# Experts of graph layer 2 in pairs, with eight messages per pair, in a fused graph, attention and mixture-of-experts kernel

**Trace summary.** One profiled execution on the slowest core, in us unless ns is written; L12 is line 12 of the kernel. 1 busy time (PEld: TensorE's weight loads), 2 busy tenths in 40 slices (PEclk: granted clock), 3 DMA queues, 4 the chain that ended last, 5 costly groups with the idle time before them and its releaser, 6 DMA issues.

```text
span 4290.6 us, 89964 instructions
## 1 busy us (share of the span) xinstructions
PE 3795.8 (88%) x27204; PEld 3077.1 (72%) x27205; DVE 2535.7 (59%) x8946; ACT 1196.4 (28%) x3161; POOL 3077.6 (72%) x3315
## 2 busy tenths in 40 slices
PE   5968888787887888888888999999999999999999
PEld 4855555565655655665557888888888888888888
DVE  8855555555555545555555666666666666666664
ACT  2521011101101111010013444444444444444444
POOL 3347777777777777777776777777777777777773
PEclk9989999989999899889998999999999999999999
DMA  4154444444444444444443444444443444443442
GB/s 155 51 192 127 133 125 131 132 127 133 131 127 133 131 126 135 127 130 133 125 130 102 119 119 116 118 119 116 118 120 115 119 118 116 119 119 115 120 118 63
DMA packets 269256, 525.71 MB, mean 123 GB/s; under 512 B 62088, under 2 KB 168080, under 8 KB 269200
## 3 DMA queue, kind: packets, MB, share of 16 engines
q0 software_dynamic: 150144, 410.19, 33.6%
q1 hardware_dynamic: 119056, 114.93, 8.1%
HBM read 471.66 MB, written 53.22 MB: 122 GB/s over the span
## 4 chain that ended last, share of the span: by engine, by line
PE 57%; DMA 15%; DVE 8%; POOL 7%; issue 7%; ACT 4%; SPq 1%; DVEq 1%; ACTq 0%; POOLq 0%
PE bank L1320 56%; DMA gs<-h_d,src_row 15%; POOL gs L571 7%; ACT L732 1%; PE bank L1342 1%; ACT bank L732 1%; DVE ss L1098 1%; DVE w L1222 1%; DVE rstd L752 1%; ACT w L735 1%; DVE rstd L751 1%; DVE rstd L753 1%; DVE st L760 1%; DVEq L1098 0%; DVE u L1258 0%
## 5 line engine op out<-in xcount | busy, mean ns | idle before, releaser
L571 POOL DMA_INDIRECT gs<-h_d,src_row x3126 | 2994.2, 958 | 996.3 <-issue 544.3
L1320 PE MATMUL bank<-gs,ss 128*128 128x256 f32 x7028 | 1915.8, 405 | 297.9 <-DMA gs<-h_d,src_row 291.2
L1320 PEld LDWEIGHTS bank<-gs,ss 128*128 128x128 f32 x7028 | 1280.7, 197 | 724.5 <-DMA gs<-h_d,src_row 541.6
L1098 DVE TENSOR_SCALAR ss<-iw,dst_all,ew_all 128x128 f32<-128x128 f32 x3514 | 986.6, 355 | 649.7 <-PE bank L1320 620.5
L732 ACT ACTIVATE bank<-bank,eb1c 128x128 f32<-128x128 f32 x1616 | 450.3, 341 | 630.6 <-PE bank L1320 617.5
L1320 PE MATMUL bank<-experts,w 128*128 128x256 f16 x4848 | 587.9, 273 | 27.5 <-DVE w L1222 27.5
L1320 PE MATMUL bank<-w,experts 128*128 128x128 f16 x9696 | 607.5, 219 | 0.0
L1320 PEld LDWEIGHTS bank<-w,experts 128*128 128x128 f16 x9696 | 571.6, 98 | 40.0 <-issue 16.6
L1222 DVE SCALAR_TENSOR_TENSOR w<-bank,w 128x512 f16<-128x512 f32 x404 | 277.8, 688 | 472.3 <-ACT w L735 469.0
L1320 PEld LDWEIGHTS bank<-experts,w 128*128 128x128 f16 x4848 | 459.2, 98 | 91.2 <-issue 29.1
L1216 DVE SCALAR_TENSOR_TENSOR u<-bank,mask_c,u 128x256 f32<-128x256 f32 x404 | 192.5, 476 | 90.1 <-PE bank L1320 88.1
(11 more groups left out here) (272 smaller groups left out, 2996.1 us busy)
## 6 DMA issues: line engine op xcount, KB each, us to landing
gs<-h_d,src_row POOLq DMA_INDIRECT x3126, 2.8
hself<-self_d SPq DMA_DIRECT2D x100, 128.0 KB
ew_in<-in_eW SPq DMA_DIRECT2D x49, 168.0 KB, 3.0
out<-u SPq DMA_DIRECT2D x51, 128.0 KB
u<-xn_d SPq DMA_DIRECT2D x50, 128.0 KB, 3.6
h_d<-u SPq DMA_DIRECT2D x50, 128.0 KB, 2.0
self_d<-u SPq DMA_DIRECT2D x50, 128.0 KB, 2.8
u<-x_d SPq DMA_DIRECT2D x50, 128.0 KB
```

Of the source, the lines that this page charges most:

```text
L571: pool.indirect_dma_start(gs[:, n, :], None, table[:, :], bass.IndirectOffsetOnAxis(ap=src_row[:, c:c + 1], axis=0), element_offset=P * D) ...
L1098: m = dve.tensor_scalar(ss[:, u % S_SLOTS, :], iw[:, :], dst_all[:, c], ew_all[:, c], ALU.is_equal, ALU.mult)
L1320: return pe.matmul(out_ap, lhsT, rhs, start=first, stop=last, **kw)
```

**Old kernel.**

- median of three runs: 4293.48 us
- the profiled execution: its own time, and its span in the trace: 4292.4 us, 4290.6 us
- TensorE busy: whole span; from 3000 to 3400 us: 88%; 395.9 of 400 us
- granted TensorE clock from 3000 to 3400 us: 1.00
- GpSimd, VectorE, ScalarE busy, whole span: 72%, 59%, 28%
- layer 2: first message product: 2282.6 us
- layer 2: first gather after the detour for overflowing edges: 2277.8 us
- median time of a gather from issue to landing: 2.8 us

**Reference program.**

```python
def _gcn_conv(x, edge_index, edge_weight, W, b):     # once for each of two layers
    ...
    msg = h[row] * norm[:, None]                     # 200000 edges, 6250 nodes, 256 features
    out = jax.ops.segment_sum(msg, col, num_segments=n)
    return out + b
...
x = x + _block7(_block6(xn)) @ Wp.T + bp + mix(xn)   # two graph layers, linear attention beside them
def _L0_ffn_ref(x, Wg, bg, W1, b1, W2, b2):          # on the layer-normed x; D = 256, H = 512, 8 experts, top 2
    gate_scores = x @ Wg + bg
    _, idx = jax.lax.top_k(gate_scores, K)
    mask = jax.nn.one_hot(idx, E, dtype=x.dtype).sum(axis=-2)
    h = jax.nn.gelu(jnp.einsum('td,edh->teh', xf, W1) + b1[None], approximate=False)
    y = jnp.einsum('teh,ehd->ted', h, W2) + b2[None]
    out = jnp.einsum('ted,te->td', y, mf)
```

**Modification.** Layer 2 is laid out anew. A window has four stretches, each of eight messages (the last twelve) followed by `expert_out`, `hidden`, `expert_out`, `hidden`, where the second products stand two experts behind the first ones. A tile's experts 0 and 1 come at the end of the window in which its epilogue (projection, layer norm) runs, experts 2 to 7 in the window after that. The zeroed tiles are gone: windows 0 and 1 leave out the experts that don't exist. The bias product has a bank region of its own and is added after expert 3, and expert 0 starts the sum from the residual. On VectorE the reading of a window's accumulator and its scatter matrices move to other places, and the sync engine's loads and stores follow the new numbering. The diff, cut to its core (the removed bodies stand above):

```diff
-LATE = NE // 2
+EARLY = 2
+PAIRS = NE // 2
...
-            return (w, k + LATE) if k < NE - LATE else (w + 1, k - (NE - LATE))
+            return (w - 2, k + EARLY) if k < NE - EARLY else (w - 1, k - (NE - EARLY))
+        def added(n, e):
+            return (NE + 1) * n + (e + 1 if e < 4 else e + 2)
+        def added_bias(n):
+            return (NE + 1) * n + 5
...
+            def gelu(w, k):
+                n, e = expert_of(w, k)
+                g = NE * n + e
+                act.wait_ge(s["hid_ps"], g + 1)
+                for j in range(HBLK):
+                    act.activation(hid[e % 2][:, j, :], hid[e % 2][:, j, :], ACT.Gelu,
+                                   scale=1.0 / (Z_UP * W_UP), bias=eb1c[:, e, j:j + 1]).then_inc(s["gelu_done"], 1)
+                if not isinstance(n, int) or g > 1:
+                    act.wait_ge(s["y_ps"], g - 1)
+                act.wait_ge(s["gelu_done"], HBLK * (g + 1))
+                act.activation(hT_part[e % 2][0][:, :, :], hid[e % 2], ACT.Copy,
+                               scale=H_UP).then_inc(s["h_high"], 1)
+            def window2(w, epilogue=True, experts=True):
+                n = w - 1
+                for d in range(PAIRS):
+                    if epilogue and d == 1:
+                        act.wait_ge(s["x2_tp"], n + 1)
+                        act.wait_ge(s["p_ps"], n)
+                        act.copy(xT[:, :, :], half(1)).then_inc(s["x2T_set"], 1)
+                    if experts and d == 1:
+                        act.wait_ge(s["mt_ps"], n)
+                        act.wait_ge(s["b2_ps"], n - 1)
+                        act.copy(maskT[:, :], bank[3][0:NE, P // 2:P // 2 + P]).then_inc(s["maskT_set"], 1)
+                    if epilogue and d == PAIRS - 1:
+                        act.wait_ge(s["z3_tp"], n + 1)
+                        act.wait_ge(s["zc_set"], n)
+                        act.wait_ge(s["g_ps"], n)
                         act.copy(zT[:, :, :], half(1)).then_inc(s["zn_set"], 1)
...
+                        act.wait_ge(s["zn_set"], n + 1)
+                        act.wait_ge(s["hid_ps"], NE * n)
                         act.activation(nT_part[0][:, :, :], zT[:, :, :], ACT.Copy, scale=Z_UP).then_inc(s["zc_high"], 1)
...
+                    if experts:
+                        gelu(w, 2 * d - 2)
+                        gelu(w, 2 * d - 1)
+            window2(1, experts=False)
+            window2(2)
...
             over(1)
...
+            def add_expert(n, e):
+                dve.wait_ge(s["y_ps"], NE * n + e + 1)
+                if e:
+                    dve.wait_ge(s["facc"], added_bias(n) if e == 4 else added(n, e - 1))
+                else:
+                    dve.wait_ge(s["mask_set"], n + 1)
+                    dve.wait_ge(s["out_stored"], 16 * n)
+                dve.scalar_tensor_tensor(out=u8[:, :], in0=wide((7, 5)[e % 2]), scalar=mask_c[:, e:e + 1],
+                                         in1=(u8 if e else u4)[:, :], op0=ALU.mult, op1=ALU.add).then_inc(s["facc"], 1)
+            def add_bias(n):
+                dve.wait_ge(s["b2_ps"], n + 1)
+                dve.wait_ge(s["facc"], added(n, 3))
+                dve.tensor_tensor(u8[:, :], bank[3][:, D:2 * D], u8[:, :], ALU.add).then_inc(s["facc"], 1)
+            def hidden_low(n, e):
+                dve.wait_ge(s["h_high"], NE * n + e + 1)
                 dve.scalar_tensor_tensor(out=hT_part[e % 2][1][:, :, :], in0=hid[e % 2], scalar=H_UP,
                                          in1=hT_part[e % 2][0][:, :, :], op0=ALU.mult,
                                          op1=ALU.subtract).then_inc(s["h_low"], 1)
...
+            def masks(tc, n):
+                dve.wait_ge(s["g_ps"], n + 1)
+                tc.link(dve.tensor_tensor(lg[:, :], bank[3][:, 0:NE], bgr[:, :], ALU.add))
...
+                dve.tensor_scalar(mask_n[:, :], rank[:, :], 2.0, None, ALU.is_lt).then_inc(s["mask_done"], 1)
+                dve.wait_ge(s["mask_done"], n + 1)
+                dve.tensor_scalar(mask_c[:, :], mask_n[:, :], 1.0 / (H_UP * W_UP), None,
+                                  ALU.mult).then_inc(s["mask_set"], 1)
+            links2 = ch.n + W * L1_LINKS + LN_LINKS
+            def window2(w, msgs=True, last=False, epilogue=True, experts=True, adds=True):
+                tc = Chain(dve, s["dve_links"], links2 + (LN_LINKS if experts else 0), LN_LINKS + 5, w - 2 if experts else 0)
...
+                first = isinstance(w, int) and w == 0
                 if epilogue:
...
+                    dve.wait_ge(s["main_used"], (W + w) * USES + S_SLOTS)
+                    dve.wait_ge(s["self2_done"], w)
+                    dve.scalar_tensor_tensor(out=u7[:, :], in0=acc, scalar=dis[:, bass.ds(w, 1)], in1=hself[:, :],
                                              op0=ALU.mult, op1=ALU.add).then_inc(s["acc2_read"], 1)
...
+                if msgs and not first:
+                    scatter_group(v, 1, at, uses)
+                if adds:
+                    add_expert(w - 3, NE - 2)
+                    add_expert(w - 3, NE - 1)
+                if epilogue:
+                    dve.wait_ge(s["acc2_read"], w)
+                    dve.wait_ge(s["x1_in"], 16 * w)
+                    dve.wait_ge(s["x2_tp"], w - 1)
                     dve.scalar_tensor_tensor(out=u3[:, :], in0=u7[:, :], scalar=0.0, in1=u1[:, :], op0=ALU.max,
                                              op1=ALU.add).then_inc(s["x2_done"], 1)
...
+                if experts:
+                    hidden_low(w - 2, 0)
+                if msgs and not first:
+                    scatter_group(v, 2, at, uses)
+                if experts:
+                    masks(tc, w - 2)
+                    hidden_low(w - 2, 1)
+                if msgs and not first:
+                    scatter_group(v, 3, at, uses)
+                if experts:
+                    add_expert(w - 2, 0)
+                if msgs:
+                    scatter_group(v, 4, at, uses)
+                if experts:
+                    add_expert(w - 2, 1)
+                    hidden_low(w - 2, 2)
+                if msgs:
+                    scatter_group(v, 5, at, uses)
+                if experts:
+                    hidden_low(w - 2, 3)
+                if experts:
+                    add_expert(w - 2, 2)
+                if msgs:
+                    scatter_group(v, 6, at, uses)
+                if experts:
+                    add_expert(w - 2, 3)
+                    hidden_low(w - 2, 4)
+                if msgs:
+                    scatter_group(v, 7, at, uses)
+                if experts:
+                    hidden_low(w - 2, 5)
+                if epilogue:
+                    n = w - 1
+                    dve.wait_ge(s["p_ps"], n + 1)
+                    dve.wait_ge(s["r_in"], 16 * (n + 1))
+                    dve.tensor_tensor(u4[:, :], wide(4), u2[:, :], ALU.add).then_inc(s["x3_done"], 1)
+                    dve.wait_ge(s["x3_done"], n + 1)
+                    dve.wait_ge(s["z3_tp"], n)
+                    layer_norm(dve, tc, (u4[:, :], u5[:, :]))[0].then_inc(s["z3_done"], 1)
+                if experts:
+                    add_bias(w - 2)
+                if msgs:
+                    scatter_group(v, 8, at, uses)
+                    dve.wait_ge(s["self2_in"], 16 * (w + 1))
+                    dve.scalar_tensor_tensor(out=hself[:, :], in0=hself[:, :], scalar=dis[:, bass.ds(w + 1, 1)],
+                                             in1=vec[:, 1, :], op0=ALU.mult, op1=ALU.add).then_inc(s["self2_done"], 1)
+                if epilogue:
...
+                                             in1=nT_part[0][:, :, :], op0=ALU.mult, op1=ALU.subtract).then_inc(s["zc_set"], 1)
+                if experts:
+                    hidden_low(w - 2, 6)
+                    add_expert(w - 2, 4)
+                    hidden_low(w - 2, 7)
+                    add_expert(w - 2, 5)
+                if msgs and not last:
+                    dve.wait_ge(s["main_set"], v + USES)
+                    set_window(1, w + 1, w + 1)
+                    scatter_group(v_next, 0, at_next)
+                assert tc.n == (5 if experts else 0) + (LN_LINKS if epilogue else 0), tc.n
+            window2(0, epilogue=False, experts=False, adds=False)
+            window2(1, experts=False, adds=False)
+            window2(2, adds=False)
+            with dve.Fori(3, W - 1) as w:
                 window2(w)
             window2(W - 1, last=True)
             window2(W, msgs=False)
             window2(W + 1, msgs=False, epilogue=False)
+            add_expert(W - 1, NE - 2)
+            add_expert(W - 1, NE - 1)
...
-            pe.sem_inc(s["y_ps"], 2 + LATE)
-            pe.sem_inc(s["hid_ps"], LATE)
             pe.wait_ge(s["ew_low"], W)
             pe.wait_ge(s["h2_done"], W + 1)
             over(1)
...
+            def hidden(n, e):
+                pe.wait_ge(s["zc_set"], n + 1)
+                if not isinstance(n, int) or NE * n + e > 1:
```

(166 more changed lines are left out.)

59 lines of the change are left out of this document (2 added, 57 removed).

**Predicted.** The prediction took GpSimd's gathers to bound layer 2 as tightly as TensorE, 40.1 us per window. Its sum was 4293.5 - 2 + 10.6 + 1.3 + 2 = 4305 us, range 4292 to 4322 us.

**Effect.** The edit cost 0.62% of the run time.

The kernel after takes 4320.57 us (median of 8 runs, 4316.8 to 4323.8) beside 4293.71 us for the kernel before (8 runs, 4290.96 to 4299.88): ratio 1.0062, 95% interval 1.0051 to 1.0073. It is 27 us slower.

What follows compares the result with a forecast made beforehand.

Steps and rivals of the forecast that it cites:

- The savings turn into waits for gathers: Layer 2's windows: about 32 us of dummies and perhaps 22 us of waits removed from TensorE nearly all become gather waits.
- The products that move behind the last message: End of the kernel: 16 hidden and 18 expert_out left instead of 12 and 14, adding 10.6 us.
- the small ones: End of the kernel: small products that move behind the last message add 1.3 us.
- I add 2 us: End of the kernel: layer norm and transposes are waited for, without messages to cover them; 2 us added.
- A gain of 1 us: Window's end: twelve messages in a row need gathers early, keeping TensorE behind them; 1 us gain allowed.
- 1 us for the memsets: Ahead of the first gather: memsets that are gone save 1 us.
- Nothing in the change makes a gather shorter: GpSimd in layer 2: gathers stay at 1.254 us each, so 32 still take 40.1 us.
- the last message at its landing without new waits at the end (4292 us): Fast side, kernel's end: TensorE catches the last message at landing, 6 us earlier, no new waits, old ones gone; 4292 us.
- wait of 0.8 us per window for VectorE: Slow side, every window: a new wait behind VectorE's longer order exceeds the 0.45 us removed and adds 17 us.

**Why the prediction was right in direction and under half the size.**

The prediction gave 4305 us, 11.5 us more, and 4320.6 us were measured, 27 us more (29.1 us between the two profiled executions). The main cause is the part behind the last message: it grew from 48.0 to 71.2 us, by 23.2 us; the other 5.9 us lie ahead of it. The 32 us of dummy experts (the work on the zeroed tiles in the first two windows) and the wait of 0.45 us per window that the change removed brought nothing, because the gathers set the pace.

**The savings turn into waits for gathers: right.** The prediction held that 32 gathers at 1.254 us make the same 40.1 us as a window of TensorE. With a third of the products of every `hidden` left out of the kernel before, 176 us less in the windows, the time was the same within 0.2% (4295.89 beside 4297.15 us). With the dummies put back into the kernel after, it took 1.0063 times the time of the kernel before (4323.14 us, interval 1.0046 to 1.0080), and 1.0062 times without them.

**The products that move behind the last message, 10.6 us, and the small ones, 1.3 us: right.** A tile's experts come two slots later, so 16 `hidden` and 18 `expert_out` are left there in place of 12 and 14. Four experts' products added at the end of the kernel before cost it 8.5 us and lengthened that part by 8.6 us, two waits being covered. TensorE's busy time there grew by 17.8 us (38.4 to 56.2), which is these 10.6 us, the 5.9 us of slow clock below, and 1.3 us for the small products.

**"I add 2 us" for waits at the end: this is the term that was sized wrong, by 9 us.** The waits there sum to 12.1 us in place of 6.7 us, 5.4 us more, and in addition the prediction had no term for the clock, which makes 11.3 us. Three of these waits lasted 2.73, 2.75 and 3.01 us, and the granted clock behind them was 0.50 to 0.52, which is 1.2 GHz; the products there took 1.7 + 2.8 + 1.4 = 5.9 us longer than at 2.4 GHz. With idle products in the waits the slow ones were gone, and that part fell from 71.2 to 65.4 us. The half clock does not follow every such wait: in the profile with the dummies put back the products behind the wait of 2.73 us ran at 1.00, and that part took 68.6 us, so the 5.9 us can differ between executions. The Trainium skill, TensorE: Matmul & The Clock Gate, Part 1, gives the same two levels and says that idleness brings the lower one; the trace agrees, with 0.50 to 0.52 behind these waits and 1.00 in the windows with messages, save for the wait just named. Two of the three waits came from ScalarE's order: the copies of a turned tile and mask stand ahead of the Gelu of experts 2 and 3, and ScalarE idled 4.3 us for a tile that TensorE turns only after its pair. In a window with messages eight of them stand in between and TensorE has no such wait; behind the last message nothing stands there. With the Gelu first, that part fell to 62.0 us, 9.2 us less. The third wait, of 2.75 us, stayed; no run took it away. The account of the 23.2 us is thus 10.6 (products) + 5.4 (waits) + 5.9 (clock) + 1.3 (small products).

**"A gain of 1 us" ahead of the last message, and 1 us for the memsets: the gains came, but the sum ahead of that message was wrong in sign.** In the profiles the last message ended 5.9 us later. The last gather's message did come sooner, 8.7 in place of 11.1 us behind the gather's start, which is more than the 1 us granted. But the row of 1559 gathers took 1960.3 in place of 1953.7 us. "Nothing in the change makes a gather shorter" was true, and the prediction did not ask whether something makes it longer. The four profiles of the new layout that have all its operations have rows of 1960 to 1961 us, the three of the old layout 1952 to 1956 us, so it belongs to the layout. The gaps stayed at 0.30 us; the gathers themselves got longer. A VectorE operation that scales the window's own rows, on two SBUF tensors, meets a gather in nearly every window (35 gathers of 1.10 us or more between 2600 and 4200 us, some 40 windows), which then takes 1.12 in place of 0.95 us; over the whole row these gathers hold 6.4 of the 6.65 us. With that operation left out the row shortened by only 1.3 us, as another one met a gather instead. The Trainium skill, GPSIMD Engine Reference, Specifications, names contention of GpSimd with VectorE instructions that have two SBUF inputs; the gathers of 1.12 and 1.02 us beside such operations agree. The remaining 1.7 us of the 5.9 lie ahead of layer 2's gathers. There the memsets did bring what was granted: from layer 1's last operation on VectorE to the first gather it took 9.2 in place of 10.2 us. But that operation itself came 2.7 us later, in code that the change leaves alone; in the eight profiles it lies anywhere between 2267.6 and 2276.5 us.

**The sides that did not come.** TensorE did not reach the last message at its landing without new waits at the end (4292 us), and no wait of 0.8 us per window for VectorE arose: in the middle the only wait of a window is 0.4 to 0.6 us for a gather. The upper end of the predicted range, 4322 us, was reasoned from the wait for VectorE; that 4320.6 us lies within it is luck, since the end of the kernel brought those microseconds.

**What to carry to other kernels.**

An engine that is 99% busy need not be the bound. Look for another queue whose period is the same, here gathers with a gap that never grows, and ask what happens when either gets shorter. Where one such row paces the loop, count what is left behind its last item; putting each stage further behind the one before lengthens exactly that part. Program orders that a full loop body hides are bare in the last passes, where their waits can also take TensorE's clock down. Give those passes an order of their own.

**What was not expected of the hardware.**

Adding 2.6 us of idle products to each of three waits made a kernel 5.8 us shorter behind its last message, since the granted clock there stayed at 0.99 in place of 0.90. And gathers whose gaps never grow beyond 0.30 us still depend on VectorE: beside one operation on two SBUF tensors a gather took 1.12 us when the operation started 0.17 us ahead of it and 0.97 us when it started 0.33 us behind the gather's start, beside another such operation 1.02 us; nine in ten of all gathers took 0.94 to 0.96 us. Which of them meet is a matter of phase, since both repeat with the window.
